# The column maximum of a unit as one VectorE instruction in the last two attentions of a two-layer hybrid block

### Which function is being tuned?

```python
x = x + attn_a(layernorm(x));  x = x + ffn(layernorm(x))            # causal, one head
x = x + attn_b(layernorm(x), rel_table);  x = x + ffn(layernorm(x)) # "POS": 16 heads, relative positions
x = x + L1_attn_a(layernorm(x));  x = x + L1_ffn(layernorm(x))      # "FULL": 16 heads of 4, all keys
x = x + L1_attn_b(layernorm(x));  x = x + L1_ffn(layernorm(x))      # "WINDOW": 16 heads of 8, banded
# inside L1_attn_a (H = 16, Dh = 4)
energy = jnp.einsum('nqhd,nkhd->nqkh', q, k)
att = jax.nn.softmax(energy / scale, axis=2)
out = jnp.einsum('nqkh,nkhd->nqhd', att, v)
# inside L1_attn_b (H = 16, HD = 8, W = 128)
scores = jnp.einsum('bhqd,bhkd->bhqk', q, k) / jnp.sqrt(HD)
allowed = (j <= i) & (j >= i - W)
attn = jax.nn.softmax(jnp.where(allowed, scores, -1e9), axis=-1)
```

### What was edited?

In `pipeline`, `split` is 1 for every unit. The column maximum of unit k is one instruction over all of its columns, right after the scores in the order, and the row maximum of unit k-1 follows it. `colmax` itself is unchanged.

```diff
@@ pipeline
     for k in range(last + 1):
         scored, many = k < len(units), units[0][0] != "a"
         tight = scored and units[k][0] == POS and k >= 2
-        split = 2 if scored and units[k][0] in (FULL, WINDOW) and k >= 1 else 1
+        split = 1
         if scored:
             scores(k, 0)
             if tight:
                 shift(k - 2)
             scores(k, 1)
             if not tight:
                 colmax(k, 0)
         order.some(due.get(3 * k, []))
...
         if 0 <= k - 1 < len(units):
             u = units[k - 1]
             order.add("turn", *u)
         if tight:
             colmax(k, 0)
         if split == 2:
             colmax(k, 1)
```

### What does the profiler show before the change?

How to read it: one execution, slowest core, us unless ns; L and a number is a source line. 1 busy time by engine, 2 the same in 40 slices (tenths; PEclk the granted TensorE clock), 3 DMA queues, 4 the chain that set the end, 5 groups by cost and what they waited for, 6 DMA issues and landing times.

```text
span 395.9 us, 9462 instructions; the slowest of 8 cores (391.2 to 395.9 us)
## 1 busy us (share of the span) xinstructions
PE 315.0 (80%) x3952; PEld 261.0 (66%) x3952; DVE 232.1 (59%) x624; ACT 152.5 (39%) x358; POOL 30.0 (8%) x32
## 2 busy tenths in 40 slices
PE   7888391999999999967826899897875829996874
PEld 5668281899999987845725676775664626774653
DVE  5675542465445554842336888895537618986535
ACT  2333210144333343441212666566561303545660
POOL 7000000096204000000000000000000000000000
PEclk9899666899999999986577999999997578999999
DMA  7620376705022000012011000000000296000000
GB/s 159 189 105 0 86 176 137 161 2 110 2 50 61 2 2 2 2 22 60 2 38 44 2 2 3 2 2 2 2 0 0 81 159 82 2 3 2 0 2 27
DMA packets 19145, 17.65 MB, mean 45 GB/s; under 512 B 1184, under 2 KB 18080, under 8 KB 18464
## 3 DMA queue, kind: packets, MB, share of 16 engines
q1 hardware_dynamic: 19104, 17.05, 19.5%
HBM read 12.59 MB, written 4.46 MB: 43 GB/s over the span
## 4 chain that ended last, share of the span: by engine, by line
PE 61%; ACT 13%; DVE 11%; DMA 8%; issue 5%; SPq 1%; ACTq 0%; DVEq 0%
PE SB L859 10%; PE MB L961 8%; PE SB L881 8%; PE SB L830 6%; ACT PT L1084 5%; PE SB L842 4%; ACT sq L1161 4%; DMA QH<-q_scratch 3%; DMA QO<-slots_q 2%; PE TB L871 2%; PE SB L902 2%; DVE MX L1247 2%; PE SB L961 2%; PE SB L834 2%; PE SB L752 2%
## 5 line engine op out<-in xcount | busy, mean ns | idle before, releaser
L1084 ACT ACTIVATE PT<-SB 128x512 f32<-128x512 f32 x156 | 84.8, 594 | 111.1 <-PE SB L881 111.0
L1247 DVE TENSOR_REDUCE MX<-SB 128x128 bf16<-128x512 f32 (+3 forms) x122 | 100.1, 824 | 25.1 <-PE SB L830 13.0
L1255 DVE TENSOR_REDUCE NM<-TB 128x2 bf16<-128x256 bf16 (+2 forms) x83 | 38.7, 466 | 37.2 <-PE TB L871 36.9
L881 PE MATMUL SB<-negident_b,NM 128*128 128x256 bf16 (+1 forms) x372 | 49.1, 259 | 3.6 <-DVE NM L1255 3.5
L830 PE MATMUL SB<-QO,KO 128*128 128x128 bf16 x368 | 35.1, 229 | 20.7 <-DMA KO<-slots_k 8.1
L859 PE MATMUL SB<-QH,W 128*128 128x128 f32 x320 | 48.7, 290 | 0.0
L830 PEld LDWEIGHTS SB<-QO,KO 128*128 128x128 bf16 x368 | 23.4, 102 | 33.5 <-issue 20.0
L859 PEld LDWEIGHTS SB<-QH,W 128*128 128x128 f32 x320 | 41.3, 196 | 0.0
L961 PE MATMUL MB<-PT,VO 128*16 128x128 f32 x1088 | 36.5, 274 | 1.5 <-DVE xb L1409 0.6
L881 PEld LDWEIGHTS SB<-negident_b,NM 128*128 128x128 bf16 x372 | 30.9, 98 | 9.8 <-DVE NM L1255 5.9
L842 PE MATMUL SB<-QP,KP 128*128 128x64 bf16 x512 | 28.9, 196 | 8.4 <-issue 8.4
(11 more groups left out here) (212 smaller groups left out, 394.9 us busy)
## 6 DMA issues: line engine op xcount, KB each, us to landing
QH<-q_scratch SPq DMA_DIRECT2D x4, 1024.0 KB, 8.5
W<-packed_dram SPq DMA_DIRECT2D x1, 1874.0 KB, 12.6
PT<-packed_dram SPq DMA_DIRECT2D x1, 968.5 KB, 8.6
W<-packed_dram SPq DMA_DIRECT2D x1, 932.0 KB, 6.9
slots_k<-K SPq DMA_DIRECT2D x4, 192.0 KB, 5.2
slots_q<-Q SPq DMA_DIRECT2D x4, 192.0 KB, 2.9
KP<-slots_k SPq DMA_DIRECT2D x4, 192.0 KB
QP<-slots_q SPq DMA_DIRECT2D x4, 192.0 KB
```

The costliest lines, as they stand in the source:

```text
L881: ins = pe.matmul(dst, NM[:, r, i:i + 1].broadcast_to([P, P]), negident_b[:, :].unsqueeze(1).broadcast_to([P, reps, P]), start=False, stop ...
L1084: act.activation(probs(a, 2 * it + hg)[:, t, h0:h0 + nh, i0:i0 + ni], slots(a, r)[:, t, :, :], ACT.Exp, scale=8.0 ** -0.5).then_inc(draine ...
L1247: ins = dve.tensor_reduce(dst, src, AX.X, ALU.max)
L1255: dve.tensor_reduce(NM[:, r, 0:q], TB[:, 0:P * q].rearrange("p (q j) -> p q j", q=q), AX.X, ALU.max).then_inc(rowmax_ready, 1)
```

### What were the times without the change?

| | us |
|---|---|
| median of 3 runs | 397.1 (396.87 to 397.19) |
| the profiled execution | 397.66 |
| its span on the slowest core, core 0 | 395.9 (others 391.2 to 394.9) |
| PE busy | 315.0 (80%) |
| DVE (VectorE) busy | 232.1 (59%) |
| ACT (ScalarE) busy | 152.5 (39%) |
| chain that ended last | PE 61%, ACT 13%, DVE 11%, DMA 8%, issue 5% |

### Faster or slower?

Change in run time: +0.56%.

With the change the kernel takes 399.3 us (median), before it 397.1 us: the ratio is 1.0056 with a 95% interval of 1.0033 to 1.0079, so it is slower by 1.3 to 3.1 us. The forecast was 398.7 us. One of its six runs was slow (416.9 us); the ratio is that of the fast runs.

What follows compares the result with a forecast made beforehand. TensorE was taken to set the pace, with the row maximum delayed by the joined reduce. Terms 0.5 + 0.6 + 0.5 + 0.5 - 0.5 gave 1.6 us slower: 398.7 us, range 396.4 to 400.8 us.

Steps and rivals of the forecast that it cites:

- That TensorE sets the pace and VectorE's saved time is worth little: Last two attentions: TensorE busy 23.0 of 25.0 us; VectorE saves some 3 us in all, nearly all into idle time.
- The steady loop of the second attention: Second attention's even loop: row maximum about 0.03 us late once per pair of units, 15 pairs, 0.5 us slower.
- The steady loop of the third attention: Third attention's loop: row maximum ends 344.31 against a start at 344.29; 0.1 us in each of 6 pairs, 0.6 us slower.
- The last units of the second attention: End of second attention, where TensorE already waits for the row maximum: the half microsecond counts in full, 0.5 us slower.
- Slots with norm or residual work between the two reduces: Slots with such work between the two reduces, where slack is thinner: put at 0.5 us slower.
- The credit of 0.5 us for places where VectorE is the limit: Places where VectorE is the limit: 0.5 us set against the losses, as a gain.
- strongest rival: Loop slack just suffices, 3 us of VectorE time pay in each attention's crowded last third: about 395.5 us; faster given 0.16.

### Why was the prediction right, and in which terms it was off?

The prediction said 398.7 us, slower by 1.6 us, with a range of 396.4 to 400.8 us. The kernel took 399.3 us, 2.2 us slower (1.3 to 3.1).

The main cause is the order of work on VectorE: what stood between the two halves of a unit's column maximum now stands behind the whole of it, 0.54 us later. Mostly this is the row maximum of the unit before, for which TensorE's subtraction and ScalarE's exponential wait; in one slot of the third attention it is a residual addition, for which TensorE waits 0.53 us more. With the same two halves as before, both put ahead of the row maximum, the kernel was slower still, by 4.1 us (ratio 1.0104, 1.0071 to 1.0137), so the joined instruction as such isn't the cause. With the first piece at three quarters of the columns, which halves the delay, the two attentions were 0.5 us longer instead of 3.1.

Point by point:

- **That TensorE sets the pace and VectorE's saved time is worth little: right.** It was said that joining two reduces of 683 ns into one of 1215 saves only 0.07 us of VectorE, because neighbours overlap. In the timelines two halves back to back take 1.28 us and the joined reduce 1.21 to 1.23. VectorE's busy time on the slowest core fell by 2.2 us (232.1 to 229.9), where some 3 were said. The saving does exist: with both halves ahead of the row maximum the exponentials were 0.10 us later in each second unit, with the joined reduce 0.03. Against the kernel before, it bought nothing.
- **The steady loop of the second attention: right in size for a pair, but counted for too many pairs.** It was said that the row maximum would be 0.03 us late in each pair of units, 0.5 us over 15 pairs. It was 0.03 us in each of the 8 pairs that run evenly (0.25 us in all). The remaining units belong to the crowded part.
- **The steady loop of the third attention: 0.08 us in each pair where 0.1 was said, and in three pairs, not six.** Of the 0.6 us forecast there were 0.23 there and 0.24 at units 4 and 5, where the loop goes over from 512 to 1024 score columns.
- **The last units of the second attention: 0.5 us was said to count in full.** The step to unit 30 grew by 0.52 us; unit 31 gave 0.28 back. Net 0.24. In the third attention TensorE's wait for the row maximum of unit 14 grew likewise, from 1.20 to 1.74 us, but the step to that unit's exponential did not grow (0.06 us less): ScalarE was busy with two functions of a norm until then, before and after.
- **Slots with norm or residual work between the two reduces: put at less than half of what they cost.** 0.5 us was said. Units 19 to 29 of the second attention brought 0.81 us and unit 13 of the third 0.53: 1.3 us. The 0.53 are not the row maximum's. There a residual addition on VectorE came behind the joined reduce, and TensorE waited 0.53 us for it, ahead of the weighing that writes the bank the addition reads. Before the change TensorE did not wait there; it waited 0.59 us with both halves ahead of the row maximum, 0.26 with three quarters and one quarter, and not at all in the two kernels that kept the halves in this unit. In the second attention TensorE's wait for such an addition grew from 0.47 to 0.65 us, and ScalarE's idle time ahead of one late exponential from 0.71 to 1.00, with the row maximum late. With halves in these units and joined reduces in the steady ones, no step of the second attention from unit 19 on was longer than before by over 0.01 us.
- **The start of the second attention: missing from the sum.** The pipeline has no lead there, so the first row maximum comes 0.53 us later (3.32 us after the first scores on every core, 2.79 before), and the first exponential 0.40 us later. Before, only a half stood ahead of that row maximum. The next unit adds 0.40 in the median, but not on every core: its step is 1.79 us on 2 cores, as on 7 of 8 before, and 2.15 to 2.22 on the other 6. On those 6 the granted clock was 0.50 over the 5.9 us from the first scores, and the four subtracting matmuls of unit 0 took 1.03 to 1.04 us; on the 2 it was 0.71 to 0.72, and they took 0.61. The long step came on 1 core of 8 before, on 6 with both halves ahead of the row maximum, on 7 with the joined reduce in the second attention alone, on 1 with the three-quarter piece, and on 4 where the first row maximum stood as before and only the second stood behind a joined reduce. A late row maximum thus seems to keep TensorE at its lower clock for longer; this is read from the counts and not isolated. The start costs 0.8 us in all, left out of the sum.
- **The credit of 0.5 us for places where VectorE is the limit: not found.** The only steps that became shorter follow a step that had grown.

So the mechanism and the direction held, and the sum of 1.6 us was put together from terms that were off on both sides; that it lies so near the measured 2.2 us is in part luck. By the traces it should have been 3.0 us: 0.8 us at the start and 0.8 us in the crowded slots were missing, the credit of 0.5 had no ground, and the steady loops and the last units were some 0.7 us too high. The measured 2.2 us (1.3 to 3.1) lies between the two. The time outside the attentions was 1.6 us shorter in the profiled execution after the change than in the one before, with the same instructions; how much of the gap between 3.0 and 2.2 is chance of the profiled executions stays open.

The prediction named as its strongest rival that the slack in the loops would just suffice and that the VectorE time saved would pay in the crowded last third of each attention, for about 395.5 us. It fell in that last third: there the slack ran out instead, and the units came later (0.81 and 0.53 us).

VectorE's reduce takes, for 256, 512, 768 and 1024 elements in a row, 413, 684, 955 and 1219 ns in these runs: 0.27 us for each 256 elements and about 0.14 us for each instruction. The Trainium skill, page "VectorE: DVE Perf Modes", section "The TRN2 errata — SBUF-src ops pay a fixed extra latency per instruction", gives (N+151)/0.96 ns for an fp32 add with N elements; as an estimate from that formula, these sizes would take 424, 691, 957 and 1224 ns. The reduces from PSUM here agree with it within 3%.

### What carries over to other kernels?

Before merging two instructions of an engine, look at everything that stands between them in its order, and at who waits for it. The gain is one instruction's share of occupancy (0.07 us here). The price is up to what the merged instruction takes longer than its first part (0.54 us here), wherever the thing between them is waited for. Measure the slack of that wait in each stage of a pipeline apart: the even loop absorbed nearly all of it here, while the start, several of the crowded units, and the end of the second attention did not. Even where the slack nearly sufficed, merging gained nothing here: joined in the steady units only, the kernel was at a ratio of 1.0012 (0.9992 to 1.0031).

### What did the runs show of the hardware that I had not expected?

In the last units of the third attention TensorE's granted clock can fall for some microseconds, in some cores of every kernel here, the kernel before too. The step to the last unit is then about 3.1 to 3.6 us long instead of 2.55: on 2 of 8 cores before, 6 after, 2 with both halves ahead of the row maximum, 6 with the third attention unchanged, 3 and 4 in the others. The fall follows TensorE's wait for the row maximum of unit 14, but the counts don't go with the length of that wait, so the change is not shown to be the cause. The stretches of core 1 of the kernel before (us; busy time and count of PE, PEld, DVE, ACT, POOL; granted clock; DMA):

```profile
358.00:362.00 4.00, 2.75 (x43) 1.90 (x42) 1.89 (x8) 1.83 (x5) 0.00 (x0) 0.68 0.00 0
362.00:366.00 4.00, 3.35 (x46) 2.67 (x45) 1.10 (x5) 1.75 (x4) 0.00 (x0) 0.89 0.00 0
```

and of core 5 of the changed kernel:

```profile
360.00:363.00 3.00, 0.84 (x12) 0.67 (x12) 2.56 (x14) 1.59 (x5) 0.00 (x0) 1.00 0.00 0
363.00:367.00 4.00, 3.89 (x57) 3.00 (x61) 1.15 (x5) 1.80 (x5) 0.00 (x0) 0.57 0.01 2
```

On core 5 TensorE was busy for 0.84 of 3 us, and was then granted 0.57 of its full 2.4 GHz for the next 4 us, most of it at the level of 1.2 GHz: 32 weighing matmuls took 1.69 us there, against 1.07 on core 0 of the same kernel, at full clock. A single profile of one core thus can't judge a change of half a microsecond in that stretch, while the steps between units 4 and 13 agreed within 0.02 us on all eight cores.
